# Twelve ternary chunks moved into V's second block, V's stores ahead of K's tables, K's sums in three banks

**Trace summary.** The page is one execution under the profiler, slowest core; times in us unless marked ns, Lnnn a source line. Parts: engine busy times, 40 slices in busy tenths (PEclk is TensorE's granted clock), DMA queues, the critical chain, the costliest instruction groups (busy, mean ns, idle before and its releaser), DMA issues.

```text
span 1126.1 us, 20764 instructions; the slowest of 8 cores (1116.1 to 1126.1 us)
## 1 busy us (share of the span) xinstructions
PE 1049.7 (93%) x6924; PEld 555.7 (49%) x6924; DVE 740.0 (66%) x1286; ACT 467.9 (42%) x753; POOL 199.7 (18%) x212
## 2 busy tenths in 40 slices
PE   0998999999999998899999799999999899999998
PEld 0553444444444443344444466666666644444443
DVE  2782454578888775368883599999999666663111
ACT  1783333333333232111111599999999611110000
POOL 0020100000000000000000256666666400000000
PEclk9999999999999998999999799999999999999999
DMA  8988679753958687815101022554235260006222
GB/s 189 281 264 195 122 171 218 170 117 104 219 167 201 202 221 214 189 41 113 38 26 38 2 77 77 132 170 114 40 95 96 40 224 1 1 1 216 83 76 75
DMA packets 40747, 141.25 MB, mean 125 GB/s; under 512 B 5058, under 2 KB 9154, under 8 KB 36674
## 3 DMA queue, kind: packets, MB, share of 16 engines
q1 hardware_dynamic: 30658, 104.23, 28.8%
q0 software_dynamic: 9984, 35.66, 18.8%
HBM read 147.21 MB, written 26.21 MB: 154 GB/s over the span
## 4 chain that ended last, share of the span: by engine, by line
PE 72%; DMA 9%; issue 7%; DVE 6%; ACT 4%; SPq 1%; DVEq 0%; ACTq 0%; POOL 0%; POOLq 0%
PE ps L420 23%; PE ps L411 16%; PE ps L613 10%; PE ps L519 10%; PE ps L543 4%; PE ps L490 3%; DVE RW L864 3%; PE ps L557 3%; DMA RW<-wqkv 2%; DMA RC<-wfT 2%; DMA vhbm<-stg 2%; DMA role_s<-role 2%; ACT RW L710 1%; ACT RC L716 1%; PE ps L445 1%
## 5 line engine op out<-in xcount | busy, mean ns | idle before, releaser
L420 PE MATMUL ps<-RA,RW 128*128 128x512 bf16 x1536 | 337.0, 383 | 10.2 <-ACT sq L679 5.2
L420 PEld LDWEIGHTS ps<-RA,RW 128*128 128x128 bf16 x1536 | 151.1, 98 | 195.6 <-issue 17.6
L411 PE MATMUL ps<-RW,RA 128*128 128x512 bf16 x1024 | 227.4, 383 | 0.0
L864 DVE TENSOR_SCALAR_CACHE_REDUCE RW<-ps 128x1152 f32<-128x1152 f32 x128 | 173.3, 1354 | 36.5 <-PE ps L493 29.7
L411 PEld LDWEIGHTS ps<-RW,RA 128*128 128x128 bf16 x1024 | 100.4, 99 | 120.0 <-issue 4.7
L381 POOL TENSOR_SCALAR RW<-RW,rinv 128x1152 bf16<-128x1152 bf16 x86 | 105.3, 1224 | 180.1 <-DVE rinv L878 179.5
L490 PE MATMUL ps<-RB,RC 128*128 128x512 bf16 (+1 forms) x384 | 110.0, 334 | 20.7 <-DVE RW L864 10.3
L519 PE MATMUL ps<-RB,RC 128*128 128x512 bf16 x512 | 112.3, 379 | 0.0
L710 ACT ACTIVATE RW<-RW,negm 128x1152 bf16<-128x1152 f32 x86 | 108.5, 1262 | 0.0
L809 DVE TENSOR_TENSOR ps<-ps,sq 128x512 f32<-128x512 f32 x90 | 62.6, 696 | 64.9 <-ACT sq L679 64.8
L676 ACT ACTIVATE RB<-ps,qkw_s 128x512 bf16<-128x512 f32 x64 | 44.0, 687 | 139.8 <-PE ps L420 132.3
(11 more groups left out here) (98 smaller groups left out, 1171.2 us busy)
## 6 DMA issues: line engine op xcount, KB each, us to landing
RW<-wqkv POOLq DMA_DIRECT2D x48, 512.0 KB, 14.8
RB<-x_all SPq DMA_DIRECT2D x16, 1024.0 KB, 7.4
RB<-wfT SPq DMA_DIRECT2D x24, 512.0 KB, 6.1
RB<-rrT SPq DMA_DIRECT2D x24, 512.0 KB, 7.4
ffhbm<-stg SPq DMA_DIRECT2D x16, 512.0 KB, 8.7
RB<-wo POOLq DMA_DIRECT2D x16, 512.0 KB, 5.4
RA<-x_all SPq DMA_DIRECT2D x8, 1024.0 KB, 9.3
y<-sq SPq DMA_DIRECT2D x32, 256.0 KB, 2.2
```

The costliest lines, as they stand in the source:

```text
L411: m = e.matmul(bank(g % 3), xlnT(d, 128 * t, 128), wslot(b)[:, 512 * d:512 * (d + 1)], start=(d == 0), stop=(d == 15))
L420: m = e.matmul(bank(g % 3), wslot(b)[:, 512 * d + 128 * hh:512 * d + 128 * (hh + 1)], xlnT(d, tok, 512), start=(d == 0), stop=(d == 15))
L864: e.tensor_scalar(out=sm(i), in0=scores(i), scalar1=-1.0, scalar2=None, op0=ALU.mult, op1=ALU.min, accum_out=negm[:, i % 4:i % 4 + 1]).the ...
```

**Timings so far.**

| what | value |
|---|---|
| time, median of 3 runs | 1131.54 us (1129.95 to 1131.87) |
| the profiled execution | 1127.66 us |
| its span, slowest core (core 6) | 1126.1 us |
| spans of the cores | 1116.1 to 1126.1 us |
| PE busy | 1049.7 us, 93% |
| DVE busy | 740.0 us, 66% |
| ACT busy | 467.9 us, 42% |
| chain that ended last | PE 72%, DMA 9%, issue 7%, DVE 6%, ACT 4% |

**Task.**

```python
x = x + attn(layernorm(x))       # RMS norm and rope on Q and K, window of 1024, 16 heads of 128
x = x + ffn(layernorm(x))
# attn: qkv = h @ Wqkv; q, k = rope(rmsnorm(q)), rope(rmsnorm(k)); softmax(q k^T) v; @ Wo
# ffn:
x_q = ternary_quantize(x, 0.33, 0.5)
w_q = ternary_quantize(weight, 0.2, 0.6)
return einsum('bsd,od->bso', x_q, w_q + rram_variation)
```

**Change tried.** The chunks before group 96 go from 48 to 44, and those of K's last block from 16 to 8. The other twelve (52 to 63) are made between rope steps 3 and 16 of K, in the V blocks from group 127 on. They are loaded into the region of K's raw tables once the tables are made, use `sq` for their scratch and one half of `stg` for their output. SyncE issues these loads and stores at fixed places between V's stores. In groups 112 to 115 the store of V now comes before the load of K's raw tables. ScalarE waits for all 64 chunks before it empties the first group of V's last block, whose destination is the same region. K's four sums go to banks 5, 6, 7 and 5, and attention waits for each head's rope instead of all of them.

```diff
--- before.py
+++ after.py
@@ -31,7 +31,11 @@
 VLAG = 1
 NSTEP = NH * NQ
 NFF = 64
-NFF_B = 48
+NFF_B = 44
+NFF_K = 52
+LATE_LOAD_AT = {V1 + 18: 28, V1 + 20: 29, V1 + 23: 30, V1 + 25: 31}
+LATE_STORE_AT = {V1 + 19: 13, V1 + 24: 14, V1 + 29: 15}
+FF_LATE = {3: 52, 4: 53, 5: 54, 6: 55, 8: 56, 9: 57, 10: 58, 11: 59, 13: 60, 14: 61, 15: 62, 16: 63}
 
 
 FF_AT = {}
@@ -41,13 +45,14 @@
 def plan():
     slots = []
     for c in range(4):
-        slots += [Q0 + 8 * c + o for o in ((1, 3, 5, 7) if c % 2 == 0 else (1, 3, 5, 6, 7))]
+        slots += [Q0 + 8 * c + o for o in ((1, 3, 5, 7) if c % 2 == 0 else (2, 4, 6))]
     for p in range(NH):
         ROPEQ_AT[53 + 36 * p // 15] = p
-    for g in range(53, 110):
+    for g in range(53, 96):
         if g not in ROPEQ_AT:
-            slots += [g] * (2 if g in (91, 93, 95, 98, 103) else 1)
-    assert len(slots) == NFF and sum(g < 96 for g in slots) == NFF_B
+            slots += [g] * (2 if g in (91, 93, 95) else 1)
+    slots += [97, 98, 100, 102, 103, 105, 107, 108]
+    assert len(slots) == NFF_K and sum(g < 96 for g in slots) == NFF_B
     for u, g in enumerate(slots):
         FF_AT.setdefault(g, []).append(u)
 
@@ -146,7 +151,7 @@
 
     QACC = [3, 4]
     KACC = [6, 7, 3, 4]
-    ONESB = 5
+    ONESB = [5, 5, 5, 6, 7, 5]
     q_hl = [RB[:, 16384 + 512 * i:16384 + 512 * (i + 1)] for i in range(4)]
     q_root = [RB32[:, 8192 + 512 * i:8192 + 512 * (i + 1)] for i in range(2)]
     q_rawc, q_raws = RB32[:, 9216:10240], RB32[:, 10240:11264]
@@ -172,6 +177,8 @@
         return RC32[:, 6144 + 1024 * (k % 2):6144 + 1024 * (k % 2 + 1)]
 
     def fo(u):
+        if u >= NFF_K:
+            return stg[:, 2048 + 512 * (u % 4):2048 + 512 * (u % 4 + 1)]
         return stg[:, 512 * (u % 8):512 * (u % 8 + 1)]
 
 
@@ -280,6 +287,11 @@
                 e.dma_start(out=fw(k), in_=wfT_d[c][:, 1024 * i:1024 * (i + 1)]).then_inc(fw_in[k % 2], 16)
                 e.dma_start(out=fr(k), in_=rrT_d[c][:, 1024 * i:1024 * (i + 1)]).then_inc(fr_in[k % 2], 16)
 
+            def ff_store(q, half):
+                e.wait_ge(ff_out, 4 * q + 4)
+                e.dma_start(out=ffhbm[q // 4][:, 2048 * (q % 4):2048 * (q % 4 + 1)],
+                            in_=stg[:, 2048 * half:2048 * (half + 1)]).then_inc(ff_spill[q % 2], 16)
+
 
             ff_load(0)
             ff_load(1)
@@ -288,29 +300,35 @@
             e.dma_start(out=q_raws, in_=sin_d[:, 1024:2048]).then_inc(qtab_in[1], 16)
             for g in range(Q0, V1):
                 for u in FF_AT.get(g, []):
-                    if u % 2 and u // 2 + 2 < NFF // 2:
+                    if u % 2 and u // 2 + 2 < NFF_K // 2:
                         if u // 2 + 2 == NFF_B // 2:
                             e.wait_ge(q_spill[1], 16 * 8)
                         ff_load(u // 2 + 2)
                     if u % 4 == 3:
-                        q = u // 4
-                        e.wait_ge(ff_out, u + 1)
-                        e.dma_start(out=ffhbm[q // 4][:, 2048 * (q % 4):2048 * (q % 4 + 1)],
-                                    in_=stg[:, 2048 * (q % 2):2048 * (q % 2 + 1)]).then_inc(ff_spill[q % 2], 16)
+                        ff_store(u // 4, u // 4 % 2)
                 if g in ROPEQ_AT:
                     p = ROPEQ_AT[g]
                     if p >= 4:
                         e.wait_ge(q_rope, p + 1)
                         e.dma_start(out=qhbm[p], in_=qT(p, 0, 1024)).then_inc(q_spill[p // 8], 16)
-            e.wait_ge(ff_out, NFF)
+            e.wait_ge(ff_out, NFF_K)
             for g in range(V1, V3):
                 c, t = 1 + (g - V1) // 16, g % 16
+                e.wait_ge(pj_free, g + 1)
+                e.dma_start(out=vhbm[c][:, 512 * t:512 * (t + 1)], in_=vstg(g)).then_inc(v_spill[g % 4], 16)
                 if g < V1 + 4:
                     s = slice(512 * t, 512 * (t + 1))
                     e.dma_start(out=k_rawc[:, s], in_=cos_d[:, s]).then_inc(ktab_in[t], 16)
                     e.dma_start(out=k_raws[:, s], in_=sin_d[:, s]).then_inc(ktab_in[t], 16)
-                e.wait_ge(pj_free, g + 1)
-                e.dma_start(out=vhbm[c][:, 512 * t:512 * (t + 1)], in_=vstg(g)).then_inc(v_spill[g % 4], 16)
+
+                if g == V1 + 15:
+                    e.wait_ge(tab, 12)
+                    ff_load(NFF_K // 2)
+                    ff_load(NFF_K // 2 + 1)
+                if g in LATE_LOAD_AT:
+                    ff_load(LATE_LOAD_AT[g])
+                if g in LATE_STORE_AT:
+                    ff_store(LATE_STORE_AT[g], 1)
 
             e.wait_ge(pj_mm, V3)
             e.dma_start(out=RW[:, 0:1280], in_=mask_d).then_inc(mask_in, 16)
@@ -425,10 +443,12 @@
                 if n == 0:
                     e.wait_ge(c_in[2], 16)
                 e.wait_ge(hl_out, 2 * (n + 1))
-                if n >= 1:
+                if n in (1, 2):
                     e.wait_ge(rms_std, n)
-                e.matmul(bank(ONESB), ones[:], hl[0], start=True, stop=False)
-                e.matmul(bank(ONESB), ones[:], hl[1], start=False, stop=True).then_inc(ones_mm, 1)
+                if n == 5:
+                    e.wait_ge(rms_std, 3)
+                e.matmul(bank(ONESB[n]), ones[:], hl[0], start=True, stop=False)
+                e.matmul(bank(ONESB[n]), ones[:], hl[1], start=False, stop=True).then_inc(ones_mm, 1)
 
             e.wait_ge(c_in[4], 16)
             has_halo = e.value_load(role[0:1, 0:1])
@@ -494,6 +514,9 @@
                 return m
 
             def s_wide(n, halo):
+                p, j = divmod(n, NQ)
+                if j == 0:
+                    e.wait_ge(k_rope, 2 * (p + 1))
                 if n == 32:
                     e.wait_ge(q_back[0], 16)
                 if n == 64:
@@ -511,7 +534,6 @@
 
             e.wait_ge(mask_in, 16)
             e.wait_ge(pj_free, END)
-            e.wait_ge(k_rope, 32)
             def wo_part(n, p0, p1):
                 j, c = divmod(n, 4)
                 for p in range(p0, p1):
@@ -625,7 +647,7 @@
                 if g < Q0 and g >= 4:
                     e.wait_ge(v0_spill[g % 4], 16 * (g // 4))
                 if g == V1:
-                    e.wait_ge(ff_spill[0], 16 * 8)
+                    e.wait_ge(ff_spill[0], 16 * 7)
                 if V1 + 4 <= g < V3:
                     e.wait_ge(v_spill[g % 4], 16 * ((g - V1) // 4))
                 dst = vstg(g) if g < V3 else RC[:, 8192 + 512 * (g - V3):8192 + 512 * (g - V3 + 1)]
@@ -652,7 +674,7 @@
 
             def rms_root(n, dst, scale, b):
                 e.wait_ge(ones_mm, n + 1)
-                e.activation(out=dst, in_=bank(ONESB), func=AF.Sqrt, scale=scale, bias=b).then_inc(rms_std, 1)
+                e.activation(out=dst, in_=bank(ONESB[n]), func=AF.Sqrt, scale=scale, bias=b).then_inc(rms_std, 1)
 
 
             e.wait_ge(c_in[3], 16)
@@ -683,7 +705,7 @@
                     rms_root(1, q_root[1], 1.0 / 16.0, 128.0 * RMS_EPS)
             for g in range(V1, END):
                 if g == V3:
-                    e.wait_ge(tab, 12)
+                    e.wait_ge(ff_out, NFF)
                 v_evac(g)
                 if g in (116, 118, 120, 122):
                     n = (g - 116) // 2
@@ -758,17 +780,20 @@
                 e.wait_ge(fw_in[k % 2], 16 * (k // 2 + 1))
                 if u >= 1:
                     e.wait_ge(ff_out, u)
-                e.tensor_single_scalar(tmp[:, 0:512], fw(k)[:, c], 0.2, ALU.is_gt).then_inc(ff_gt, 1)
+                t = tmp if u < NFF_K else sq.bitcast(BF16)
+                e.tensor_single_scalar(t[:, 0:512], fw(k)[:, c], 0.2, ALU.is_gt).then_inc(ff_gt, 1)
                 e.wait_ge(ff_gt, u + 1)
-                e.scalar_tensor_tensor(tmp[:, 512:1024], fw(k)[:, c], -0.2, tmp[:, 0:512], ALU.is_lt, ALU.subtract).then_inc(ff_lt, 1)
+                e.scalar_tensor_tensor(t[:, 512:1024], fw(k)[:, c], -0.2, t[:, 0:512], ALU.is_lt, ALU.subtract).then_inc(ff_lt, 1)
                 e.wait_ge(fr_in[k % 2], 16 * (k // 2 + 1))
                 e.wait_ge(ff_lt, u + 1)
                 if u == 0:
                     for i in range(4):
                         e.wait_ge(v0_spill[i], 16 * 4)
-                if u % 4 == 0 and u >= 8:
+                if u % 4 == 0 and u > NFF_K:
+                    e.wait_ge(ff_spill[(u // 4 - 1) % 2], 16 * ((u // 4 - 1) // 2 + 1))
+                elif u % 4 == 0 and u >= 8:
                     e.wait_ge(ff_spill[u // 4 % 2], 16 * (u // 8))
-                e.scalar_tensor_tensor(fo(u), fr(k)[:, c], 1.0 / 0.6, tmp[:, 512:1024], ALU.mult, ALU.subtract).then_inc(ff_out, 1)
+                e.scalar_tensor_tensor(fo(u), fr(k)[:, c], 1.0 / 0.6, t[:, 512:1024], ALU.mult, ALU.subtract).then_inc(ff_out, 1)
 
             def split(n, acc, hl):
 
@@ -834,10 +859,10 @@
                 tables(2 + n, sqs(n), k_rawc[:, c], k_raws[:, c], k_cos[:, c], k_sin[:, c])
 
             e.wait_ge(rms_acc, 96)
-            e.wait_ge(ff_out, NFF)
+            e.wait_ge(ff_out, NFF_K)
             split(2, KACC[0], k_hl[0:2])
```

(5 more changed lines are left out.)

**Estimate beforehand.** The prediction took TensorE to set the end through all projection stages. Some 14 us freed, less 9 us of waiting and 2 us of slow matmuls, left a gain of about 3: 1129 us, between 1119 and 1138.

**After the run.** Change in run time: +0.86%.

The kernel became slower. The time went from 1130.89 to 1140.96 us (medians), a ratio of 1.0086, 95% interval 1.0068 to 1.0103. Some executions of either kernel fell into a slower state (one of these six after the change, 1239.42 us): the medians count them, all ratios leave them out.

The account below looks back on a forecast made before the run.

Parts of the forecast that it names:

- a gain of 14 us: TensorE, K's last block and V's second block: both breaks go, 7.5 and 6.3 us, together some 14 us.
- 11 us of new waiting: TensorE in V's last block: a new break of 9 us before its last 13 groups, plus 2 us of slow matmuls.
- about 9 us of waiting in VectorE's line: VectorE in the V blocks: waiting with the first late load issued beside four weight loads, about 9 us.
- two prices for a load near a burst of weights: Loads beside a burst of weight loads in the earlier trace: 7.04 us in one place, 17.46 in another.
- both old breaks of TensorE: TensorE's idle times late in K's last block, 5.15 us, and in V's second block, 4.77 us; the change attacks both.
- The one late in K's last block: TensorE waits 5.15 us, then slow matmuls add about 2.3; eight chunks instead of sixteen should remove it: 7.5 us.
- The one in V's second block: TensorE waits 4.77 us for a root behind a V store, then runs slow about 1.5; reordering saves 6.3 us.
- K's tables would end some 45 us after V's start: VectorE: K's tables should end near 45 us, counted from V's start.
- The 123 us for tables, seventeen rope steps and twelve chunks: VectorE from V's start: tables near 45 us, then 17 x 3.1 + 12 x 2.05, gives 123 us.
- hardly any slack: V's last block: VectorE ends at 123 us, about when TensorE runs out of its three banks, 122 us.
- The case named for the other side: First late load takes 17 us or more: TensorE's new break grows to 16 us, time near 1136 us; slower 0.35.
- The 2 us of slow matmuls behind the new break: TensorE's matmuls run slow in connection with the new 9 us break before its last 13 groups: 2 us more.

**Why the prediction was wrong.**

It forecast 1129 us, a gain of 14 us less 11 us of new waiting. The time came out 1140.96 us, slower, outside its range.

The main cause of the slowdown is VectorE's wait for the first pair of late loads. The pair is issued just as the four weight loads of V's last block start, and just when VectorE reaches the chunk that needs it. VectorE's next rope steps stand behind that chunk in the program, so it waits 18.6 us on the slowest core and 16.8 us on the mean of the cores. Everything behind shifts: 13 rope steps and eleven more chunks, then ScalarE's emptying of V's last block, then TensorE's last 13 groups. Issuing the same loads three V groups earlier, with nothing else changed, brought the kernel from 0.86% slower to 0.94% faster than before (1116.52 us).

- The step that failed is the term "about 9 us of waiting in VectorE's line". It was set between two prices for a load near a burst of weights, 7.04 and 17.46 us, and no reason was given for the value. But the load at 7.04 us had been issued before the weights, and the one at 17.46 us after them, as the late pair is: fetched at 504.27 us, behind weights issued from 503.15 us, its second half took 19.63 us. The pair also has two loads in one queue, and the chunk needs both. By the forecast's own times nothing could hide them: it had the load issued near 57 us after V's start, and VectorE there after 45 + 4 x 3.1 = 57.4 us. With the weights held back the same wait measured 5.2 us (1127.49 us).
- The trace of the kernel before had a nearer price than the two. A whole pair issued 4 us behind a burst of weights landed 13.8 and 20.0 us later, and VectorE waited 7.71 + 5.40 = 13.1 us for it though it still had other work at first:

```profile
408.46 2.12 POOL L362 DMA_DIRECT2D RW<-wqkv  x4 [73.86 <-PE ps L420]
...
412.52 0.33 SPq L280 DMA_DIRECT2D RC<-wfT  x1
412.90 0.53 SPq L281 DMA_DIRECT2D RC<-rrT  x1
...
426.36 0.43 DVE L761 TENSOR_SCALAR tmp<-RC 128x512 bf16<-128x512 f32 x1 [7.71 <-DMA RC<-wfT]
...
432.98 0.69 DVE L771 SCALAR_TENSOR_TENSOR stg<-RC,tmp 128x512 bf16<-128x512 f32 x1 [5.40 <-DMA RC<-rrT]
```

- With that term the late chunks cost 19.9 us in the V blocks (187.8 us with them, 167.9 us with them put back and the rest of the change kept) instead of the 11 us forecast. Of these, 9.2 us go when the weights are held, 18.0 us when the loads are issued earlier instead, and 1.9 us remain.
- That both old breaks of TensorE would go was right, and their sizes nearly. The one late in K's last block was put at 7.5 us; the stretch from Q to V became 6.3 us shorter. The one in V's second block was put at 6.3 us and measured 5.1 us, with the late chunks put back and the rest of the change kept. So 11.4 us came free, not 14.
- That K's tables would end some 45 us after V's start was right: 46.0 us on core 6 (from 445.46 to the end of the last table operation, 490.74 + 0.68). The 123 us for tables, seventeen rope steps and twelve chunks (its terms add up to 122.3) were right as well, counted to the first emptying of V's last block and not, as one sentence of the forecast has it, of the third: with the loads issued earlier, ScalarE's emptying that waits for all chunks began 121.8 us after TensorE's first V matmul (562.05 - 440.27).
- That the two would meet with hardly any slack, so that a wait of VectorE comes back as a break of TensorE, was right. With V's stores of one block issued by ScalarE instead of SyncE (1136.58 us) TensorE no longer stopped behind them, and VectorE's wait came back as one break: 17.6 us of wait and 17.3 us of break on the mean of the cores.
- The case named for the other side was a first late load of 17 us or more and a time near 1136 us. The pair did take that long, 20 us until its second half had landed; the time lay 5 us beyond, about half of it because the gain was smaller too. The forecast held this to be the less likely side, though the nearest rows spoke for it.
- The 2 us of slow matmuls behind the new break were right: the 208 matmuls after it took 46.5 to 47.8 us on the eight cores, against 44.9 us at the 216 ns of an unbroken stretch.

**What to carry to other kernels.**

When work moves to a place with no slack, price its first load by what is in flight at the moment of its issue and by how soon it is needed, not by a value between loads elsewhere: here a pair issued just behind a burst of weights took 20 us, and 6 to 7 us with the burst held back. Issue such a load before the burst, as soon as its buffer is free; here that alone turned +0.86% into -0.94%. And where several waits end in one gate, follow the chain to the engine that opens the gate last: moving V's stores to another queue took away two visible breaks, 3.63 and 5.28 us, on the way to it, but they came back at the gate and next to nothing was saved (1.0072 instead of 1.0086 of the time before).

**What the hardware showed.**

The transfers of the kernel after on core 6, 503 to 525 us (queue, packets, MB, share of 16 engines; then output, KB each, median us from issue to landing):

```profile
q0 software_dynamic: 556, 2.04, 60.0%
q1 hardware_dynamic: 572, 1.72, 28.6%
...
RW<-wqkv POOLq DMA_DIRECT2D x4, 512.0 KB, 16.4
RC<-wfT SPq DMA_DIRECT2D x2, 512.0 KB, 18.3
RC<-rrT SPq DMA_DIRECT2D x2, 512.0 KB, 21.5
vhbm<-stg SPq DMA_DIRECT2D x4, 128.0 KB, 18.1
```

The weight loads, issued from 0.7 us ahead, did not block the other queue; both moved together, with a nearly equal number of packets, 556 and 572. But a packet of the weights held the engines about twice as long (60.0% against 28.6%). The pair that landed in 6 to 7 us when the weights were held back took 20 here, and stores of V of 128 KB behind it 18.1 us. The Trainium skill, "DMA: Bandwidth & Descriptors", section "Queues, rings and completion order", says that each DMA engine takes packets from its queues in turn; the equal counts agree with that.

One thing lay outside every edit: ScalarE's first emptying of Q, before any code that differs, came at 109.9 to 112.7 us on the mean of the cores from one profiled execution to another. That is as much as some of the terms above, and a reason to read stretches rather than points in time.
